# Second-layer sums of edge groups at every second FFN step, in groups of two or three

### What is the reference?

```
x = x + L0_gnn(layernorm(x), edge_weight1, W, b, src, dst)        # 6250 x 256, 106250 edges
x = x + L0_ffn(layernorm(x), ...)                                 # 8 experts, top 2, hidden 512
x = x + L1_gnn(layernorm(x), edge_weight, Wp, bp, W1, b1, W2, b2, src, dst)
x = x + L1_ffn(layernorm(x), ...)                                 # 8 experts, top 2, hidden 256

def L1_gnn(x):
    h = relu(x @ Wp.T + bp)                                       # 128 columns
    agg = sqrt(segment_sum(edge_weight * (h ** 2)[src], dst))
    return h @ W1.T + b1 + agg @ W2.T + b2

def L1_ffn(x):
    probs = softmax(x @ router_w.T); combine = top 2, normalized
    return x + sum over e of combine[:, e] * (gelu(x @ w1[e] + b1[e]) @ w2[e] + b2[e])
```

### What does the change do?

In the second layer (`self.i == 1`), after the groups have been placed, those of every odd step are moved behind to the next even step. The step's groups are then summed one after the other into the same bank, at different columns, as one turn. A broadcast (always at an even step) and a batch of sums (now always at an even step too) thus come in turn, and each kind keeps one bank. Their one-hots are made together by VectorE at the odd step before, and their windows are added together at the odd step behind, so at an odd step VectorE does both, and at an even one neither. The arithmetic and the number of instructions of each kind are the same; the first layer is as it was.

```diff
                         n = turns[k][1]
                         (self.begun[n] if t == 1 and k < 4 else steps[n]).append(g)
+                if self.i == 1:
+                    for k in range(1, len(steps) - 1, 2):
+                        steps[k + 1], steps[k] = steps[k] + steps[k + 1], []
                 self.steps = steps
                 self.share()
```

### Where does the old version spend its time?

How to read it: one execution, slowest core, us unless ns; L and a number is a source line. 1 busy time by engine, 2 the same in 40 slices (tenths; PEclk the granted TensorE clock), 3 DMA queues, 4 the chain that set the end, 5 groups by cost and what they waited for, 6 DMA issues and landing times.

```text
span 3141.7 us, 45755 instructions
## 1 busy us (share of the span) xinstructions
PE 2358.0 (75%) x16398; PEld 1454.4 (46%) x16513; DVE 1859.0 (59%) x4929; ACT 1293.1 (41%) x2221; POOL 1722.9 (55%) x1678
## 2 busy tenths in 40 slices
PE   0136899989989989889999333676777778977777
PEld 0123444444545544445567233443444444566666
DVE  8464767667767766677676233354454455655555
ACT  3022444444444444444567110233333334644557
POOL 3666556565565564564320466666666666566630
PEclk9998999999999999999999555688788889987889
DMA  5533233232332332332210312211221221121210
GB/s 213 205 92 88 78 92 92 83 94 81 95 97 86 95 91 85 95 89 73 64 55 15 102 44 54 55 52 54 59 61 53 53 61 53 52 61 50 60 36 12
DMA packets 116317, 237.92 MB, mean 76 GB/s; under 512 B 30434, under 2 KB 70364, under 8 KB 115572
## 3 DMA queue, kind: packets, MB, share of 16 engines
q0 software_dynamic: 66560, 163.68, 18.8%
q1 hardware_dynamic: 49524, 71.26, 6.6%
HBM read 209.16 MB, written 25.67 MB: 75 GB/s over the span
## 4 chain that ended last, share of the span: by engine, by line
PE 45%; DVE 18%; issue 17%; another core or an unknown queue 13%; ACT 5%; DVEq 0%; DMA 0%; POOL 0%; ACTq 0%; SPq 0%
PE psY L757 16%; PE psH L721 16%; PE psM L821 4%; PE psE L711 3%; DVE hsc L1334 3%; DVE hid L1328 3%; PE psE L703 1%; ACT hid L1517 1%; DVE acc L1167 1%; PE psM L773 1%; ACT hsc L1531 1%; DVE ohbuf L1133 1%; DVE wbuf L1074 1%; ACT L1517 1%
## 5 line engine op out<-in xcount | busy, mean ns | idle before, releaser
L625 POOL DMA_INDIRECT ring<-table,src_s x1664 | 1693.2, 1018 | 1241.9 <-issue 607.8
L757 PE MATMUL psY<-hsc,wbuf 128*128 128x512 f16 (+2 forms) x4320 | 951.7, 354 | 203.4 <-DVE acc L1167 104.8
L721 PE MATMUL psH<-xnT,wbuf 128*128 128x512 f16 (+2 forms) x4320 | 943.8, 355 | 58.8 <-issue 40.1
L1517 ACT ACTIVATE hid<-psH,b,scl 128x512 f32<-128x512 f32 (+2 forms) x720 | 503.4, 699 | 798.5 <-PE psH L721 427.3
L1328 DVE TENSOR_TENSOR hid<-hid,cS 128x512 f32<-128x512 f32 (+2 forms) x720 | 426.8, 593 | 582.0 <-ACT cS L1524 243.5
L757 PEld LDWEIGHTS psY<-hsc,wbuf 128*128 128x128 f16 x4320 | 415.5, 101 | 633.2 <-DVE acc L1167 123.1
L721 PEld LDWEIGHTS psH<-xnT,wbuf 128*128 128x128 f16 x4320 | 410.1, 103 | 379.1 <-issue 101.0
L1334 DVE TENSOR_TENSOR hsc<-hid,hsc 128x512 f16<-128x512 f32 (+2 forms) x720 | 423.0, 587 | 0.6 <-ACT hsc L1531 0.3
L1531 ACT ACTIVATE hsc<-hid 128x512 f16<-128x512 f32 (+2 forms) x720 | 392.3, 545 | 40.9 <-DVE hid L1328 32.0
L711 PEld LDWEIGHTS psE<-ohbuf,ring 128*128 128x128 f32 x1664 | 256.1, 228 | 57.6 <-issue 28.6
L711 PE MATMUL psE<-ohbuf,ring 128*128 128x40 f32 x1664 | 248.8, 306 | 40.8 <-issue 25.0
(11 more groups left out here) (163 smaller groups left out, 2033.6 us busy)
## 6 DMA issues: line engine op xcount, KB each, us to landing
ring<-table,src_s POOLq DMA_INDIRECT x1664
wbuf<-w_in SPq DMA_DIRECT2D x2, 4096.0 KB, 20.8
wbuf<-x_in SPq DMA_DIRECT2D x7, 896.0 KB, 12.2
table<-ring SPq DMA_DIRECT2D x7, 896.0 KB, 3.6
feat<-table SPq DMA_DIRECT2D x11, 512.0 KB
xin<-x_in SPq DMA_DIRECT2D x11, 512.0 KB
x_d<-x SPq DMA_DIRECT2D x11, 512.0 KB
wbuf<-w_in SPq DMA_DIRECT2D x2, 2048.0 KB, 8.8
```

The costliest lines, as they stand in the source:

```text
L625: pool.indirect_dma_start(out=l.ring[:, g % l.R, k, :], out_offset=None, in_=l.table, in_offset=bass.IndirectOffsetOnAxis(ap=src_s[:, c:c ...
L721: last = mm(psH[n % 2][:, 0:l.TT[t]], l.w1(e, i, k, c), x[:, j, k, 0:l.TT[t]], start=(k == 0 and m == 0), stop=(k == KD - 1 and m == 2))
L757: last = mm(psY[d][:, 0:l.TT[t]], l.w2(e, i, c, d), h[:, j, 0:l.TT[t]], start=False, stop=(n == l.M - 1 and m == 2))
L1517: f(hid[(l.M * t + n) % HB][:, 0:l.TT[t]], psH[n % 2][:, 0:l.TT[t]], (ACT.Relu, ACT.Gelu)[l.i], scale=l.un_up, bias=l.b1[:, n // l.HC, n % ...
```

### What were the times without the change?

| | |
|---|---|
| median of 3 | 3128.02 us |
| lowest, highest | 3125.59, 3131.47 us |
| profiled execution, its span | 3143.53, 3141.7 us |
| PE busy | 2358.0 us (75%) |
| weight loads (PEld) busy | 1454.4 us (46%) |
| DVE busy | 1859.0 us (59%) |
| ACT busy | 1293.1 us (41%) |
| POOL busy | 1722.9 us (55%) |
| chain that ended last | PE 45%, DVE 18%, issue 17%, another core or an unknown queue 13%, ACT 5% |

### Faster or slower?

Slower: a run takes 0.59% more time than it did.

The changed kernel takes 3156.44 us (median of 19 runs, 3137.47 to 3172.08). The kernel before, timed in turn with it, takes 3137.45 us (19 runs, 3125.59 to 3149.59; the 3128.02 us above is the median of the first three of these). The ratio is 1.0059, with a 95% interval of 1.0042 to 1.0077: slower by 0.6%, some 19 us.

A forecast was written before the change was run, and what follows sets the result against it. The prediction took the loop between TensorE, ScalarE and VectorE as the path, with gathers capping the gain. From 3128 us, 36 us gained less 4 us for bunching gave -32 us: 3096 us, between 3055 and 3134.

The forecast's parts named there:

- waits of TensorE's second product for window additions: Second layer, full tiles: sums at even steps wait inside the second product, 46.0 us in 350; afterwards this should not bind.
- Half of what the gathers allowed: Six 512-node tiles of the second layer: of at most 12 us a tile, 6 us go, 36 us in all.
- VectorE's wait for the broadcasts: Second layer, full tiles: VectorE's next scaling waits for the broadcast's copy, 38.2 us in 350; afterwards this should not bind.
- the cap: Full tiles: 68 gathers of 0.98 us and 0.32 us issue make 88 us, so at most 12 of 100 us can go.
- The small tiles: 256-node tiles of the second layer: about one group in two steps, already in turn with the broadcasts, so little changes.
- the sum of the forecast: Whole kernel: 36 us gained less 4 us for bunching, -32 us, giving 3096 us.
- Bunching: Second layer: two or three sums of 0.98 us together, and one-hots and additions together on odd steps, cost 4 us.
- The way named as the strongest to the slower side: Full tiles: later sums free ring slots later; 3 us more in each of eight, with bunching, 3152 us; slower had chance 0.17.
- ring slots freed later: Full tiles: sums one step later free ring slots later, while GpSimd already waits 42.1 us of 350 behind unknown releasers.
- eight full tiles: Slower case: the number of full tiles that would each take 3 us more.

### Why was the prediction wrong?

The main cause of the measured loss, as far as it is shown: in the stage of the small tiles the joined sums leave TensorE as much idle time as before, but its clock is granted at the lower level for longer, and its matmuls take longer. From the 9th tile of the second layer on, the seven kernels with joined late sums and nothing filled in show a granted clock of 0.83 to 0.86 and 400.5 to 407.6 us; the three with late sums as before show 0.87 or 0.88 and 394.3 to 397.6 us. In the changed kernel the same matmuls are busy there for 324.4 us instead of 311.5, and the stretch is 7.7 us longer. TensorE idles 73.9 to 90.3 us in the seven and 79.1 to 86.2 us in the three. The idle time is cut otherwise, with one exception: the four longest pauses make 11.1 to 13.8 us together in the three, 14.7 to 23.1 us in six of the seven and 12.7 us in the seventh.

That the clock is a cause and not only a companion is supported by a run with 16 matmuls, which nobody reads, ahead of each wait for the gate weights of a small tile: clock 0.90, stretch 390.8 instead of 405.3 us in spite of more work, and the whole kernel at a ratio of 1.0013 (0.9995 to 1.0031) instead of 1.0059 (1.0042 to 1.0077). The Trainium skill says, in "TensorE: Matmul & The Clock Gate", Part 1, that the default state of this clock is throttled and activity releases it; this case agrees, 0.85 without and 0.90 with the added matmuls. Two reserves: the filled kernel ran on a chip on which the kernel before takes 3107.2 instead of 3137.5 us, so the two stretches are not quite comparable; and filling was not tried on the kernel before, so how much of its gain undoes the change, and how much it would give any kernel, is open.

The other part of the loss lies with the sums of the 512-node tiles, and how large it is stays open. Joining only those measured a ratio of 1.0023 (1.0001 to 1.0045), and joining only the later ones 1.0025 (1.0005 to 1.0046), about half each. But in two kernels that both had the gate weights ahead of the window work and moved no sum over the end of a tile, joining all sums measured 1.0063 and joining only the later ones 1.0015, which puts most of the loss with the 512-node tiles. In the profiled executions their stretch takes 597.0 to 615.5 us in four kernels without joining there (mean 603.6) and 595.0 to 628.0 us in seven with it (mean 613.3). TensorE's idle time is 149 us in the mean in both sets, its busy time 454.5 against 464.5 us. That points to longer matmuls again, but the sets overlap and the granted clocks (0.82 or 0.83 against 0.81 to 0.83) do not part, so the cause there stays open.

Step by step:

- The changed kernel was taken to shed waits of TensorE's second product for window additions, 46.0 us in 350. They went, from 85.3 us in the six dense tiles to nothing that the trace shows. Right.
- Half of what the gathers allowed was then to come back, 6 us a tile and 36 us in all. This is the step that failed: the wait for the additions was taken for time that VectorE costs TensorE. The six tiles gave back nothing. Joining there alone measured 1.0023, and the stretch takes 613.3 us in the mean with joining against 603.6 without. TensorE's idle time was only booked otherwise: in the four kernels without joining there it waits 54.3 to 85.3 us for additions and 38.5 to 51.7 us with no releaser shown, in the seven with it 0 to 21.8 us and 96.3 to 118.5 us, and both sets have 149 us of idle time in the mean.

  What lies below it is argued and not shown: TensorE seems to be late by itself. The addition that ended the longest wait (15 us) had itself waited 3.73 us, and in all VectorE's additions waited 82.1 us in these tiles, for releasers that the trace does not name; an activation of ScalarE in the same 15 us began 13 us after TensorE's product for it stands in the trace as done, with nothing else left to wait for. In the changed kernel the additions wait 22.0 us in that way.
- VectorE's wait for the broadcasts was to shrink with it. It grew from 38.2 to 86.6 us in 350. The broadcasts come from TensorE too, which fits with TensorE being late, but nothing shows that they came late for that reason.
- The gathers were named as the cap. At this pace they do not bind: in all eleven kernels, once the second layer's FFN steps run, no window was added sooner than 27 us after the last gather of its group was issued, and TensorE's waits in the dense tiles name no gather. Whether they would bind in a faster kernel was not tried.
- The small tiles were to change little, since their sums already came at about every second step. They carry part of the loss: joining only from there on measured 1.0025 (1.0005 to 1.0046). That a single sum moved by one step can matter was not asked, nor what it does to the clock, which the sum of the forecast had no term for.
- Bunching was put at 4 us. No run parts it from the move by a step; the whole loss was some 19 us, in two parts.
- The sum started from 3128 us, the median of three executions. Over 19 it is 3137.5 us, so the base was 9 us low.
- The way named as the strongest to the slower side, 3152 us, came close to the 3156 us measured, but that is luck: its mechanism, ring slots freed later, does not show, since GpSimd's waits behind unknown releasers fell from 42.1 to 39.1 us in 350. It also counted eight full tiles, where the sums of full tiles fall in six.

Three explanations that looked good were tried. Putting the joined sums on the odd steps, away from the gate weights in VectorE's order, cut TensorE's wait for those from 54.3 to 33.0 us and left the kernel at 1.0049. Putting the gate weights ahead of the window work cut that wait to 19.0 us and measured 1.0024. In both, the sums of a small tile were also taken about as early as before (6.4 and 6.8 us into the tile in the mean of eight, 6.2 before, 8.3 in the changed kernel), and the stretch of small tiles still took 407.3 and 405.7 us at a clock of 0.85. So neither the wait for the gate weights nor the late taking makes the loss there. With the gate weights ahead and the last sums of a tile kept in it as well, the kernel was at 1.0063 again; so that order is no cure, and either the 1.0024 was in part the spread of the runs or the second correction costs something itself.

### What carries over to other kernels?

Before a wait is counted as a gain, look at what the releaser was waiting for: where two engines wait for each other's last product, one of them may be late by itself, and removing the wait only moves the idle time. Where matmuls of unchanged number become busier, read the granted clock of the stretch before looking for a new dependency; the same idle time can go with a different clock. With runs that spread by 1%, compare stretches across all the kernels at hand, and trust a difference only where the sets part.

### What did the runs show of the hardware?

- With 128 matmuls added in eight small tiles a stretch took 390.8 us, and 405.3 us without them, with the granted clock at 0.90 and 0.85 (one traced execution each; on the chip of the first the kernel before takes 1% less).
- TensorE advances at times by one to three matmuls every 0.7 to 1.6 us with nothing in the profile to wait for, and this begins while the clock is granted in full (1.00 from 2315 to 2319 us in the kernel after, with PE busy for 1.82 of 4 us). What holds it is not known. One rival was not tested: an instruction queue (q8, 130 packets of 16 KB) loads one packet about every 33 us in the dense tiles, one of them at 2314.6 us, just ahead of this place. The profile does not say whose instructions these are.
- Executions of one kernel differ by 15 to 42 us in some 3140. Which stretch makes the difference was not measured within one kernel; across eleven kernels, one execution each, the stretch of the dense tiles varied most, from 595 to 628 us.
